# A two-stage graph attention kernel: the software-pipelined loop takes eight steps per trip in place of two

## The chip, the cores and the metric

The kernel runs on one core of one Trainium2 chip. The metric is device time in microseconds (us) of one execution; the time before is the median of three runs. Five engines run their own instruction streams and meet only through semaphores: TensorE (PE for its matmuls, PEld for its weight loads), VectorE (DVE), ScalarE (ACT), GpSimd (POOL) and SyncE (SP, which here only issues DMAs).

## The reference

Two attention layers over 128 graphs of 64 nodes, 384 features, each followed by a residual sum and a layer norm:

```
x = layernorm(x + L0(x))      # 6 heads of 64: softmax(q k^T / 8 + mask) v, then Wf
x = layernorm(x + L1(x))      # 12 heads of 32: h = x W; th = tanh(h)
                              # attn = leaky(th.w_src + (th.w_dst)^T), masked, softmax
                              # out = elu(attn h + b); gate = sigmoid(x H^T + Hb)
                              # gate * out + (1 - gate) * x
```

All of it is in fp32. The large products are made of three fp32r products each (high and low halves).

## The kernel before

The 8,192 tokens are cut into 32 chunks of 256 tokens (four graphs each). A chunk passes through five stages, and a **step** t works on five chunks at once: loads and splits for chunks t+1 and t+2, layer 0's projections and scores on chunk t, its softmax's end and the output product on t-1, layer 1's projections and logits' terms on t-2, layer 1's attention on t-3, gate, residual and last layer norm on t-4. In the code these are the guards `on(k)`, k from -2 to 4. There are 37 steps, 0 to 36; steps 0 to 5 fill the pipeline and steps 30 or later empty it.

Every engine has its own function `step(T, par, on)` in which the order of its work within a step is written out by hand, with every wait. `par` is the step's parity: buffers come in pairs and the step's parity picks one. The helper `steps` (L249) runs them: steps 0 to 5 are written out, then comes a loop (`nc.Fori`, L259) of 12 trips of two steps (6 to 29), then steps 30 to 36 are written out. In the written-out steps a semaphore is waited for with a constant. In the loop the step number is a register expression, so the values to wait for are worked out in registers at each step (`compute_val`, and the waits made by `wait`, L218, and `wait_apart`, L232). The loop has no barrier: each engine counts its own trips and branches back by itself. Only PE's loop has a hint of its back edge (`hint_back_edge`, L259), an instruction at the top of every trip that names the branch at its end.

What the prediction's steps touch:

- PE's step begins with the projections of q and k (`product`, L875 to L880, called from L919 and L920; the first product is `xh,wq_hi` at L877) and ends with the last product of layer 1's attention, `p1T,h` (L1030, 96 matmuls). A step's border on PE is the passage from L1030 to the next L877. Between them, among others, the transposes of x1 (L893) and of layer 0's probabilities (L939); L939 waits for `s_lrelu`, which the second leaky maximum on DVE (L747) raises.
- ACT's step begins with `below_zero` (L592), which waits for the end of PE's L1030 of the step before, and then `exp_below` (L598).
- DVE's step begins with `missing_edges` (L742) and then `elu` (L781), which waits for L598; behind it come L787, L747, L794, L753 and the second L747, back to back.
- SP issues all loads and stores of data. Instructions come into the engines by DMA packets of their own queues, which the profile lists as kind "instruction".

Of the kernel before, what the change touches and what calls it, by code (L numbers as in the profile page):

```python
# [6 lines left out]
def graph_attention_pair(nc, x_tok, x_feat, adj_heads, adj_nodes, wq, bq, wk, bk, wv, bv, wf, bf,  # L7
# [28 lines left out]
    CHUNKS = TOKENS // C  # L36
# [6 lines left out]
    LAST = 4  # L43
    MEMSETS, FIRST_MARKS, CONSTS = 10, 13, 15
    BIAS_LOADS = 16 * (4 + P // DH1 + 1)
    BIAS0_READY = 7

# [6 lines left out]
    with ctx:  # L56
# [161 lines left out]
        def wait(eng, s, T, on, k, per, n):  # L218

            if on(k):  # L220
                eng.wait_ge(s, upto(T, k, per, n))
# [27 lines left out]
        def steps(eng, step):  # L249

            first = LAST + 2
            end = CHUNKS - 1
            rounds = (end - first) // 2

            def exists(t):
                return lambda k: 0 <= t - k < CHUNKS
            for t in range(first):
                step(t, t % 2, exists(t))
            with nc.Fori(0, rounds, engines=[eng.engine], hint_back_edge=eng.engine == mybir.EngineType.PE) as i:  # L259
                for half in range(2):  # L260
                    step(i * 2 + (first + half), half, lambda k: True)
            for t in range(first + 2 * rounds, CHUNKS + LAST + 1):
                step(t, t % 2, exists(t))

        block = ctx.enter_context(nc.Block())
# [2 lines left out]
        def _(sp):  # L268
# [94 lines left out]
            load_weight(5, hw_t, after=3)  # L363
            load_terms()
            steps(sp, step)
            for i in range(2):
                sp.wait_ge(s_out[i], 16 * CHUNKS // 2)

        @block.gpsimd
        def _(pool):  # L370
# [45 lines left out]
            def biased_x(T, par, on):  # L416
                if on(0):
                    wait_dma(pool, s_tok_in, T, par, on, 0)
                    if not on(1):
                        pool.wait_ge(s_prep, BIAS0_READY)  # L420
                    wait(pool, s_y, T, on, 2, 2, 2)
# [53 lines left out]

            x_low(-1, 1, lambda k: k == -1)
            steps(pool, step)

        @block.scalar
        def _(act):  # L480
# [133 lines left out]
            act.wait_ge(s_bias_load, BIAS_LOADS)  # L614
            act.wait_ge(s_prep, BIAS0_READY - 1)

            def step(T, par, on):
# [39 lines left out]
                gate_out(T, par, on, 2)  # L657

            steps(act, step)

        @block.vector
# [404 lines left out]
```

## Time and profile before

| what | value |
|---|---|
| median of three runs | 963.6 us (963.29 to 964.33) |
| the profiled execution's own time | 962.95 us |
| its span, first to last instruction | 960.2 us |
| PE busy | 879.2 us, 92% of the span |
| PE weight loads busy | 803.6 us, 84% |
| DVE, ACT, POOL busy | 728.1 (76%), 620.7 (65%), 523.4 (55%) |
| granted TensorE clock, mean | 0.968 |

The span is cut by the profile into instructions with start, duration, line and the tiles they write and read (out<-in). "Idle before" is time in which an engine had nothing running ahead of an instruction, with what ended it; "issue" means that it waited for nothing that the profile shows. Steps of the loop run from 155.9 us to 813.1 us of the span. The 2.75 us between the span and the profiled execution's own time lie around the program.

### The profile page before, as it was taken

The numbers are of one execution on the slowest core, as the hardware profiler recorded it, in microseconds if no ns is written. First come the engines' busy times: TensorE is split into PE (matmuls) and PEld (weight loads), VectorE is DVE, ScalarE is ACT, GpSimd is POOL, SyncE is SP. The second block draws the span as 40 slices with busy tenths as digits, with TensorE's granted clock in tenths as the row PEclk, the third lists the DMA queues.
The fourth block names the chain that finished last, engine by engine and source line by source line (L and its number), as shares of the span: only waits on it lengthen the run. The fifth ranks groups of instructions, "written<-read, shape, count | busy, mean of one in ns | idle before, by whom it ended". The sixth has DMA issues, their size and how long they took to land. (4 is left out here: it accounts for less than half of the span.)

```text
span 960.2 us, 33474 instructions
## 1 busy us (share of the span) xinstructions
PE 879.2 (92%) x13094; PEld 803.6 (84%) x13094; DVE 728.1 (76%) x1229; ACT 620.7 (65%) x1256; POOL 523.4 (55%) x467
## 2 busy tenths in 40 slices
PE   4899999999999999999999999999999999995541
PEld 4788998989989998989999898998999899995441
DVE  2546877887988788789888887798878878886653
ACT  3445777676667776766677766676777676665442
POOL 4335555566565655665655556656565566554321
PEclk9999999999999999999999999999999999997775
DMA  7201122211111121101111111101111110000000
GB/s 208 87 22 39 42 60 58 58 57 28 32 53 56 56 56 56 55 26 33 53 56 56 56 56 56 33 27 52 56 56 56 56 56 21 25 20 22 24 22 33
DMA packets 51614, 47.40 MB, mean 49 GB/s; under 512 B 18800, under 2 KB 51440, under 8 KB 51568
## 3 DMA queue, kind: packets, MB, share of 16 engines
q1 hardware_dynamic: 51568, 46.76, 16.8%
q8 instruction: 32, 0.52, 0.2%
q14 instruction: 14, 0.11, 0.0%
HBM read 32.58 MB, written 14.16 MB: 49 GB/s over the span
## 5 line engine op out<-in xcount | busy, mean ns | idle before, releaser
L441 POOL TENSOR_TENSOR a<-a,st 128x768 f32<-128x768 f32 x64 | 114.3, 1785 | 209.0 <-DVE st L759 209.0
L781 DVE SCALAR_TENSOR_TENSOR u<-el,b_neg,pair 128x384 f32<-128x384 f32 x64 | 36.4, 611 | 93.3 <-ACT el L598 93.3
L877 PE MATMUL pair<-xh,wq_hi 128*128 128x256 f32 x288 | 88.0, 306 | 20.4 <-POOL xl L403 12.9
L503 ACT ACTIVATE qT<-pair,bq_col 128x256 f32<-128x256 f32 x96 | 45.6, 475 | 71.4 <-PE pair L879 71.4
L877 PE MATMUL pair<-x1h,hw_hi 128*128 128x256 f32 x288 | 83.0, 288 | 0.1
L877 PEld LDWEIGHTS pair<-xh,wq_hi 128*128 128x128 f32 x288 | 54.8, 190 | 31.9 <-issue 30.4
L878 PE MATMUL pair<-xl,wq_hi 128*128 128x256 f32 x288 | 81.2, 282 | 0.0
L879 PE MATMUL pair<-xh,wq_lo 128*128 128x256 f32 x288 | 81.2, 282 | 0.0
L877 PE MATMUL pair<-xh,wk_hi 128*128 128x256 f32 x288 | 81.0, 281 | 0.0
L878 PE MATMUL pair<-xl,wk_hi 128*128 128x256 f32 x288 | 80.8, 280 | 0.0
L879 PE MATMUL pair<-xh,wk_lo 128*128 128x256 f32 x288 | 80.8, 280 | 0.0
L878 PE MATMUL pair<-x1l,hw_hi 128*128 128x256 f32 x288 | 79.8, 277 | 0.0
L879 PE MATMUL pair<-x1h,hw_lo 128*128 128x256 f32 x288 | 79.7, 277 | 0.0
L877 PE MATMUL pair<-w_hi,x1h 128*128 128x384 f32 x192 | 69.8, 364 | 8.4 <-POOL x1l L436 8.4
L562 ACT ACTIVATE terms<-pair 96x256 fp32r<-96x256 f32 x32 | 12.1, 380 | 95.0 <-PE pair L1003 95.0
L877 PE MATMUL pair<-wf_hi,ch 128*128 128x384 f32 x192 | 68.4, 356 | 2.6 <-issue 2.6
L764 DVE TENSOR_REDUCE st<-a 128x12 f32<-128x768 f32 x64 | 60.6, 948 | 13.0 <-ACT a L580 12.9
L446 POOL TENSOR_TENSOR a<-a,st 128x768 f32<-128x768 f32 x32 | 47.2, 1474 | 42.5 <-DVE st L769 42.3
L753 DVE COPY_PREDICATED_SCALAR a<-no_edge,masked_val 128x768 f32 x64 | 69.9, 1092 | 0.1
L414 POOL TENSOR_TENSOR s<-s,st 128x768 f32<-128x768 f32 x32 | 56.4, 1762 | 24.8 <-DVE st L700 24.8
L877 PE MATMUL pair<-wv_hi,xh 128*128 128x384 f32 x192 | 67.7, 353 | 0.0
L878 PE MATMUL pair<-w_lo,x1h 128*128 128x384 f32 x192 | 66.0, 344 | 0.0
(128 smaller groups left out, 3092.6 us busy)
## 6 DMA issues: line engine op xcount, KB each, us to landing
xt<-x_feat SPq DMA_DIRECT2D x32, 384.0 KB, 3.5
xtok<-x_tok SPq DMA_DIRECT2D x32, 384.0 KB, 3.2
out<-res SPq DMA_DIRECT2D x32, 384.0 KB, 2.5
terms_scratch<-terms SPq DMA_DIRECT2D x96, 16.0 KB
adj<-adj_heads SPq DMA_DIRECT2D x32, 32.0 KB, 3.1
adj<-adj_nodes SPq DMA_DIRECT2D x64, 16.0 KB, 2.6
sum_left<-terms_scratch SPq DMA_DIRECT2D x64, 12.0 KB
sum_right<-terms_scratch SPq DMA_DIRECT2D x32, 24.0 KB
```

Source lines behind the costliest of these rows:

```text
L414: pool.tensor_tensor(s0_all(par), s0_all(par), stat0(par, 2), ALU.mult).then_inc(s_p0, 1)
L441: pool.tensor_tensor(a1_part(part), a1_part(part), stat1(0, part), ALU.subtract).then_inc(s_sub1, 1)
L446: pool.tensor_tensor(a1_part(1), a1_part(1), stat1(2, 1), ALU.mult).then_inc(s_p1b, 1)
L503: act.activation(qT[:, m, :], bank[1 - m % 2][:, 0:C], ACT.Identity, bias=bq_col[:, m:m + 1]).then_inc(s_qk_sb, 1)
L562: act.activation(terms[0:96, 0, :], bank[0][0:96, 0:C], ACT.Copy).then_inc(s_terms_hi, 1)
L753: dve.copy_predicated(a1[:, j, :], no_edge[:, :].unsqueeze(1).broadcast_to([P, J1 // 2, C]), masked_val[:, :].unsqueeze(2).broadcast_to([P ...
L764: dve.tensor_reduce(stat1_out(1, part), a1_part(part), AX.X, ALU.add).then_inc(s_sum1, 1)
L781: dve.scalar_tensor_tensor(tokens_of(u, g), tokens_of(el, g), b1_neg1[:, :], six(bank[2 + g]), ALU.add, ALU.max).then_inc(s_u1, 1)
L877: pe.matmul(out_ap, lh, rh, start=(k == 0), stop=False)
L878: pe.matmul(out_ap, lh, rl, start=False, stop=False)
L879: mm = pe.matmul(out_ap, ll, rh, start=False, stop=(k == KT - 1))
```

## The change

The loop's body holds eight steps in place of two, on every engine. The steps in the loop stay 6 to 29, in three trips in place of twelve; the steps written out ahead of it and behind it stay the same ones.

```diff
+    TRIP = 8
...
             first = LAST + 2
             end = CHUNKS - 1
-            rounds = (end - first) // 2
+            rounds = (end - first) // TRIP
...
             with nc.Fori(0, rounds, engines=[eng.engine], hint_back_edge=eng.engine == mybir.EngineType.PE) as i:
-                for half in range(2):
-                    step(i * 2 + (first + half), half, lambda k: True)
-            for t in range(first + 2 * rounds, CHUNKS + LAST + 1):
+                for t in range(TRIP):
+                    step(i * TRIP + (first + t), t % 2, lambda k: True)
+            for t in range(first + TRIP * rounds, CHUNKS + LAST + 1):
                 step(t, t % 2, exists(t))
```

With `LAST` 4 and `CHUNKS` 32, `first` is 6 and `end` is 31.

## Rows read from the trace of the kernel before

**Rows 1.** The page: busy time of the engines.

```profile
PE 879.2 (92%) x13094; PEld 803.6 (84%) x13094; DVE 728.1 (76%) x1229; ACT 620.7 (65%) x1256; POOL 523.4 (55%) x467
```

**Rows 2.** Windows: length, then busy us (and count) of PE, PEld, DVE, ACT, POOL.

```profile
0.00:200.00 200.00, 179.11 (x2439) 164.88 (x2441) 127.33 (x216) 117.76 (x236) 102.58 (x94) 1.00 0.25 69
265.57:320.38 54.81, 54.22 (x818) 49.60 (x819) 45.05 (x76) 38.23 (x79) 32.29 (x29) 1.00 0.17 49
```

**Rows 3.** Timeline of PE at borders of steps: start, length, line, operation [idle before].

```profile
291.60 1.17 PE L1030 MATMUL pair<-p1T,h 64*32 64x64 f32 x96
292.70 0.38 PE L877 MATMUL pair<-xh,wq_hi 128*128 128x256 f32 x1
...
318.83 1.17 PE L1030 MATMUL pair<-p1T,h 64*32 64x64 f32 x96
320.38 0.38 PE L877 MATMUL pair<-xh,wq_hi 128*128 128x256 f32 x1 [0.38 <-issue]
...
347.51 0.38 PE L877 MATMUL pair<-xh,wq_hi 128*128 128x256 f32 x1
```

**Rows 4.** Waits of PE between 210 and 812 us: total, times, longest.

```profile
PE pair L877 <- issue: 4.3, 11, 0.4
```

**Rows 5.** The instructions of L259: count, duration min/median/max in ns, first to last start.

```profile
L259 DVEq COMPARE_BRANCH  x12: 50/56/67, 208.9 to 811.6; - x12
L259 ACTq COMPARE_BRANCH  x12: 40/45/45, 209.3 to 812.1; - x12
L259 PEldq BRANCH_PREFETCH_HINT  x12: 31/31/45, 155.6 to 758.5; - x12
L259 PEldq COMPARE_BRANCH  x12: 88/223/261, 210.1 to 812.9; - x12
```

**Rows 6.** Timeline of DVE and PE in steps 292.70 and 320.38, around L939.

```profile
299.68 0.94 DVE L747 TENSOR_TENSOR a<-a,pair 128x768 f32<-128x768 f32 x1
300.77 0.58 PE L939 MATMUL pair<-ident,s 64*128 64x64 f32 x12
...
327.09 0.94 DVE L747 TENSOR_TENSOR a<-a,pair 128x768 f32<-128x768 f32 x1
328.45 0.54 PE L939 MATMUL pair<-ident,s 64*128 64x64 f32 x12
```

**Rows 7.** The page: DMA queues of instructions: packets, MB, share of 16 engines.

```profile
q8 instruction: 32, 0.52, 0.2%
q14 instruction: 14, 0.11, 0.0%
```

**Rows 8.** DMA queues from 0 to 200 us.

```profile
q8 instruction: 19, 0.31, 0.6%
q14 instruction: 8, 0.07, 0.1%
```

**Rows 9.** DMA queues from 210 to 811 us, every queue that moved something.

```profile
q1 hardware_dynamic: 31788, 29.53, 16.9%
```

**Rows 10.** DMA queues of instructions: 101.4 to 155.9, 814.5 to 815.6, 155.0 to 157.2 us.

```profile
q8 instruction: 7, 0.11, 0.8%
...
q8 instruction: 1, 0.02, 5.0%
...
q8 instruction: 1, 0.02, 4.3%
```

**Rows 11.** Timeline of PE: the starts of steps 4 and 5, ahead of the loop.

```profile
101.43 0.38 PE L877 MATMUL pair<-xh,wq_hi 128*128 128x256 f32 x1
...
128.56 0.38 PE L877 MATMUL pair<-xh,wq_hi 128*128 128x256 f32 x1
```

**Rows 12.** Timeline of ACT and DVE behind the first back edge.

```profile
210.46 1.05 ACT L592 ACTIVATE el<-pair,b_neg 128x384 f32<-128x384 f32 x2 [0.72 <-PE pair L1030]
...
212.59 1.14 DVE L781 SCALAR_TENSOR_TENSOR u<-el,b_neg,pair 128x384 f32<-128x384 f32 x2 [2.73 <-ACT el L598]
```

**Rows 13.** DMA issues: count, KB each, median us from issue to landing.

```profile
adj<-adj_nodes SPq DMA_DIRECT2D x64, 16.0 KB, 2.6
```

## The prediction

> **What bounds the kernel now.** I read the page first: PE is busy for 92% of the span, the next engine for 76% [rows 1]. Two steps of the loop, 54.81 us, hold 54.22 us of PE work [rows 2], so within the loop nothing but PE sets the pace, and only what lengthens or shortens PE's own stream counts. Then I looked for the place where PE stands still. Between 210 and 812 us PE has one group of waits: 11 gaps of together 4.3 us ahead of L877, released by nothing that the profile shows [rows 4]. The timeline puts them at every second border of two steps: at 320.38 PE has been idle for 0.38 us, at 292.70 and 347.51 not at all [rows 3]. The loop's compare-and-branch on PE runs 12 times, first at 210.1 us, last at 812.9 [rows 5], and eleven of those go back. So the 11 gaps are the back edges. The reader is to see there: L1030 starts 1.10 us ahead of the next L877 at an inner border (291.60 to 292.70), and 1.55 us ahead at a back edge (318.83 to 320.38): **a back edge costs PE 0.45 us** [rows 3]. PE's branch has a median of 223 ns, where those of ACT and DVE have 45 and 56 [rows 5].
>
> Last come the queues that bring instructions in: 32 packets on q8, 14 on q14 [rows 7]. PE starts 4,880 matmuls and weight loads in the first 200 us while q8 moves 19 packets, 257 to a packet [rows 2, 8]; that is the only engine with so many, so q8 is PE's. From 210 to 811 us no instruction packet moves at all, in eleven passes back [rows 9]. A trip of two steps (818 matmuls and 819 loads, 6.4 packets) stays inside PE once it has come, and so do the trips of the others.
>
> **The change part by part.** The written-out steps, buffers, waits, transfers and the work of each step stay; registers are worked out at every step as before. No step is moved past another, and SP and POOL issue the same in the same order. Three things differ.
>
> *Nine back edges go.* Twelve trips had 11, three have 2. On PE: 9 x 0.45 = **4.05 us less**. On the other engines a branch lies beside PE's work and I cost it at nothing.
>
> *What is late next.* A step that ends in a back edge takes 27.68 us (292.70 to 320.38), the next 27.13 (320.38 to 347.51) [rows 3]. The difference is 0.55, the branch 0.45. The rest, 0.10, is spent in a step that begins behind an inner border. There PE comes to L939 sooner, and the second L747 on DVE has only just ended: PE starts L939 0.15 us behind it in the step of 292.70, 0.42 us behind it in the step of 320.38 [rows 6]. DVE's chain up to it hangs on the end of PE's last product of the step before, so it doesn't add up over steps. After the change nine more steps begin behind an inner border: between 0 (step 4, which does so ahead of the loop, takes 27.13 us [rows 11]) and 9 x 0.10 = 0.9 us. I take **0.6 us more**, nearer to the loop's own rows.
>
> *The body no longer stays inside.* Eight steps hold four times 1,637, or 6,548 matmuls and loads, 25.5 packets; the trace shows 6.4 kept and doesn't show how many could be. I assume that 25.5 are not kept. Then instructions stream through the whole loop. That in itself costs PE nothing: step 4 streams, with 7 packets from 101.4 to 155.9 us, and takes the same 27.13 us [rows 10, 11]. At a back edge, though, the head of the trip has to come again. No row shows a jump to code that is not there. The bounds: below, 0, if the hint at the top of each trip [rows 5], which only PE has, lets the head be fetched ahead of the branch. Above, the fetch behind the loop's last branch: at 812.9 PE leaves the loop, and the next q8 packet lies between 814.5 and 815.6 us and takes 5.0% of 16 x 1.1, 0.88 us [rows 5, 10]. It starts some 1.7 us after the branch, so it has landed 2.6 us after it; a 16 KB transfer of SP's also needs 2.6 us from issue to landing [rows 13]. A gain is excluded. So 0 to 2.6 us at each of two back edges. One packet is fetched per 257 instructions, so the fetch runs little ahead of the code, and L1030's 96 matmuls with their loads pass in 1.17 us [rows 3]; a hint that is used only when the last packet of the trip is entered gives a head start of about 1.1 us. I take 2.6 less 1.1, 1.5 us each, **3.0 us more**.
>
> The other engines have no hint. ACT branches at 209.3, 0.8 us ahead of PE, and its first work in the trip waits for PE until 210.46 [rows 5, 12]; with the 0.27 us that L939 has to spare behind a back edge [rows 6], 1.4 us are covered. An instruction packet on q14 takes 0.1% of 16 x 200 us over 8, some 0.4 us [rows 8]; starting as late as PE's, it lands 2.1 us after the branch, so up to 0.7 us would show each time, but PE's own wait at the same place covers that. I cost it at nothing; if PE doesn't wait, it is 0 to 0.7 us twice. DVE branches at 208.9 and its first urgent work, L781, starts at 212.59 [rows 5, 12]: over 3 us of cover, nothing. On leaving the loop the hint is wrong, as today, and today's fetch there stops nobody: nothing.
>
> Sum: -4.05 + 0.6 + 3.0 = -0.4 us. The profiled execution's 962.95 us (span 960.2 and 2.75 around it) becomes 962.5. It stands 0.65 us under the median of the runs, 963.6, so I forecast **963.2 us**. A difference of 0.2%, 1.9 us, is about what a measurement of this kernel can tell from none.
>
> The row first: in the trace PE's packets are 0.52 MB in 32, 16 KB each, those of q14 0.11 MB in 14, 8 KB each [rows 7]. The Trainium skill, "Runtime: NRT & Kernel Launch", section "Instruction fetch mechanics", says that instruction memories are refilled in 16 KiB blocks in sequence, that PE's holds 128 KiB and the others' 32, and that a taken branch to a block outside the window forces a fetch before execution goes on. The trace agrees on PE's block and not on q14's; that only two blocks are kept, as the page also has it, the 6.4 packets re-run eleven times contradict. By that rule each back edge pays a whole fetch, the upper bound above: -4.05 + 0.6 + 5.2 = +1.8 us, 965.4.
>
> **The rivals.**
>
> *Faster: the head is there in time.* Either the hint fetches it early, or 25.5 packets are kept after all. For it: the hint is there, and a fetch needs only 2.6 of a trip's 217 us. Against: 257 instructions per packet, one packet after the other, speak for a fetch one packet ahead and no more. PE pays 0.45 us per back edge as now. Time: 963.6 - 3.45 = 960.2; with ACT's 0.7 twice, 961.6. Chance 0.33.
>
> *Slower: the fetch begins at the branch and meets SP's loads.* Place: PE's first L877 of a trip. SP issues the next chunk's loads just there; at 155.0 to 157.2 us, the same place in a step, a q8 packet took 4.3% of 16 x 2.2, 1.5 us in place of 0.88 [rows 10]. If the hint doesn't help, the head lands 1.7 + 1.5 = 3.2 us after the branch, 6.4 for two: -4.05 + 0.6 + 6.4 = +3, 966.6 us. It decides from 2.7 us per back edge on ((3.45 + 1.9) / 2). For it: nothing on PE covers a late head, as even today's branch shows 11 times [rows 4]. Against: the hint, and that q8's mean from 0 to 200 us is 0.6% of 16 x 200 over 19, 1.0 us [rows 8]. Chance 0.15.
>
> *No change that can be measured*: each back edge waits between 0.8 and 2.6 us. Chance 0.52, and the likeliest.
>
> **How the numbers follow.** The forecast of 963.2 is the middle case's; its own range is 961.7 to 965.5. Eight times in ten: from 960.2, the faster rival without ACT's share, to 966.0, short of the slower rival's end. Faster by over 0.2% 0.33, within 0.2% 0.52, slower 0.15.
>
> **What the changed profile would show.** Two gaps ahead of L877, some 219 us apart, in place of 11, and steps of 27.1 to 27.2 us elsewhere. On q8 some 50 packets more, spread evenly over the loop. At the two back edges a gap of about 1.9 us on PE with a q8 packet inside it. If these gaps are 0.4 us, the faster rival is right; if a packet starts more than 1.5 us behind the branch and the gap is over 3 us, the slower one. If q8 stays without packets from 210 to 811 us, the body is kept and my third part is wrong. Gaps on PE elsewhere in the loop, with a packet in them, would make streaming itself the cost, which I hold to be nothing.

## The result and the profile after

The changed kernel takes 971.11 us (median of 6 runs, 970.24 to 974.3), the kernel before 963.63 us beside it: a ratio of 1.0084, 95% interval 1.0066 to 1.0102. That is slower by 7.5 us (0.8%), and outside the range on record, whose upper end was 966.0. The profiled run is the longest of the six, 974.3 us with a span of 972.4, at a mean granted clock of 0.955; the other five have 0.959 to 0.962. Sums below are made against the profiled run.

All lines of the code behind the new constant have moved down by one: L877 is now L878, L1030 is L1031, L592 is L593. Waits of PE between 210 and 824 us, which answer to [rows 4]:

```profile
PE pair L878 <- issue: 7.3, 2, 3.7
```

Two gaps in place of 11, as forecast, but of 3.7 us each. PE's timeline at the first back edge, with the borders ahead of it and behind it, which answers to [rows 3]:

```profile
346.94 0.39 PE L878 MATMUL pair<-xh,wq_hi 128*128 128x256 f32 x1
...
373.01 1.17 PE L1031 MATMUL pair<-p1T,h 64*32 64x64 f32 x96
377.85 0.58 PE L878 MATMUL pair<-xh,wq_hi 128*128 128x256 f32 x1 [3.67 <-issue]
...
409.05 0.39 PE L878 MATMUL pair<-xh,wq_hi 128*128 128x256 f32 x1
...
436.23 0.39 PE L878 MATMUL pair<-xh,wq_hi 128*128 128x256 f32 x1
```

Read the differences between the starts. The step that ends in the back edge takes 377.85 - 346.94 = 30.91 us, the one behind it 409.05 - 377.85 = 31.20, and the next 27.18. The first extra is the gap. The second is not: nothing waits there. Its first matmul takes 0.58 us where others of its kind take 0.39. The windows show why (columns as in [rows 2]: length, busy us of PE, PEld, DVE, ACT, POOL, granted clock, DMA share, GB/s):

```profile
350.00:373.00 23.00, 22.89 (x293) 20.95 (x291) 21.00 (x35) 16.14 (x34) 12.83 (x12) 1.00 0.09 24
376.50:386.80 10.30, 8.95 (x37) 8.30 (x38) 5.34 (x8) 4.71 (x8) 0.10 (x1) 0.52 0.32 88
387.00:397.00 10.00, 10.00 (x169) 9.48 (x169) 7.11 (x11) 7.00 (x16) 6.54 (x4) 1.00 0.01 2
602.00:612.30 10.30, 9.07 (x37) 8.41 (x38) 5.36 (x8) 4.49 (x8) 0.00 (x0) 0.51 0.25 81
```

At each pause TensorE falls to half its clock, 1.2 in place of 2.4 GHz, for 10.24 us by the clock's record; the first 1.0 and 1.1 us of that still lie in the pause. In the half-clock stretch PE's timeline has the matmuls of the projections 0.21 us apart (378.44, 378.65, 378.86), behind it 0.12 (387.12, 387.23, 387.35). In both windows of [rows 2] the clock is 1.00.

The loop's branches, which answer to [rows 5], count, duration min/median/max in ns, first to last start:

```profile
L260 ACTq COMPARE_BRANCH  x3: 40/45/45, 373.2 to 823.6; - x3
...
L260 PEldq COMPARE_BRANCH  x3: 88/3487/3507, 374.0 to 824.4; - x3
```

On PE the two branches back take 3.5 us where they took 0.22; the one that leaves the loop takes 88 ns as before. The DMA queues between 374.40 and 376.00 us:

```profile
q1 hardware_dynamic: 306, 0.38, 66.7%
q8 instruction: 1, 0.02, 5.9%
```

One packet of q8, 5.9% of 16 x 1.6 = 1.51 us, amid loads that hold the engines for 67%. It starts 0.47 us behind the branch at 373.97 and lands 1.98 us behind it, and the branch ends 1.53 us after that. At the second back edge it starts 0.61 us and lands 2.11 us behind the branch, which ends 1.37 us later. The page's queue rows, against [rows 7]:

```profile
q8 instruction: 109, 1.79, 0.8%
q14 instruction: 51, 0.42, 0.1%
```

In the profiled runs the 24 steps of the loop take 668.0 us against 657.2, +10.8. By the timeline: 24 steps at 27.17 are 652.1, which is 5.1 less than before (the back edges gone); two steps with a pause, 30.91 + 30.89 - 2 x 27.17 = 7.5 more; two steps behind a pause at half the clock, 31.20 + 31.06 - 2 x 27.17 = 7.9 more. Together +10.3; the other 0.5 is spread over single steps of up to 27.39. The spans differ by 12.2: the last 1.4 lie outside the loop, 0.7 ahead of it and 0.7 behind it; ahead of it, at 45.7 us, the clock is at half for 3.41 us, which the trace of before does not show. If the pauses are as long in the other runs, the median's +7.5 leaves some 5 us for the clock, an estimate that fits the higher mean clocks of those runs.

### The profile page after: what moved, and what is told of

It is laid out like the page before. It is cut to its first block and busy times, and to the rows that moved or that the text cites. A ratio compares the mean times of both kernels' runs of the same rounds, so it can differ in the third digit from the quotient of the medians.

```text
span 972.4 us, 33216 instructions
## 1 busy us (share of the span) xinstructions
PE 889.0 (91%) x13094; PEld 812.9 (84%) x13094; DVE 731.8 (75%) x1229; ACT 622.3 (64%) x1256; POOL 527.5 (54%) x467
## 5 line engine op out<-in xcount | busy, mean ns | idle before, releaser
L878 PE MATMUL pair<-xh,wq_hi 128*128 128x256 f32 x288 | 89.9, 312 | 23.5 <-POOL xl L404 13.0
L504 ACT ACTIVATE qT<-pair,bq_col 128x256 f32<-128x256 f32 x96 | 45.7, 476 | 79.2 <-PE pair L880 79.2
L878 PEld LDWEIGHTS pair<-xh,wq_hi 128*128 128x128 f32 x288 | 56.3, 196 | 34.9 <-issue 32.5
L878 PE MATMUL pair<-x1h,hw_hi 128*128 128x256 f32 x288 | 83.0, 288 | 0.1
L878 PE MATMUL pair<-xh,wk_hi 128*128 128x256 f32 x288 | 82.5, 286 | 0.0
L878 PE MATMUL pair<-w_hi,x1h 128*128 128x384 f32 x192 | 69.8, 363 | 8.7 <-POOL x1l L437 8.7
L563 ACT ACTIVATE terms<-pair 96x256 fp32r<-96x256 f32 x32 | 12.2, 380 | 94.7 <-PE pair L1004 94.7
L878 PE MATMUL pair<-wf_hi,ch 128*128 128x384 f32 x192 | 69.1, 360 | 2.6 <-issue 2.6
L748 DVE TENSOR_TENSOR a<-a,pair 128x768 f32<-128x768 f32 x64 | 60.3, 943 | 10.0 <-ACT a L576 10.0
L878 PE MATMUL pair<-wv_hi,xh 128*128 128x384 f32 x192 | 67.7, 353 | 0.0
```

Source lines behind the costliest of these rows:

```text
L504: act.activation(qT[:, m, :], bank[1 - m % 2][:, 0:C], ACT.Identity, bias=bq_col[:, m:m + 1]).then_inc(s_qk_sb, 1)
L563: act.activation(terms[0:96, 0, :], bank[0][0:96, 0:C], ACT.Copy).then_inc(s_terms_hi, 1)
L748: dve.tensor_tensor(a1_half(part), a1_half(part), logits(part), ALU.max).then_inc(s_lrelu, 1)
L878: pe.matmul(out_ap, lh, rh, start=(k == 0), stop=False)
```

## The experiments

Theory A: eight steps are not kept in PE, the head of the trip (its first instructions) is fetched behind the branch, PE stands still, and the pause lowers the clock. Against it stand: instructions that stream through the whole loop cost the time, the other engines' heads do, or the clock falls for another reason. Each edit starts from the changed kernel.

**No loop at all: e1_unrolled.**

```diff
-            rounds = (end - first) // TRIP
...
-            with nc.Fori(0, rounds, engines=[eng.engine], ...) as i:
-                for t in range(TRIP):
-                    step(i * TRIP + (first + t), t % 2, lambda k: True)
-            for t in range(first + TRIP * rounds, CHUNKS + LAST + 1):
+            for t in range(first, CHUNKS + LAST + 1):
                 step(t, t % 2, exists(t))
```

> All 37 steps are written out, no loop on any engine, so no back edge and constant waits; instructions stream through the whole run, some 105 packets on q8. Theory A (a jump to code that is no longer inside costs, streaming doesn't): 11 x 0.45 us less than before and a few hundredths per step more, 959 us, PE steps of 27.1 to 27.2 us throughout, no gap ahead of the first q product. Rival B (streaming through the loop costs by itself): 971 us or more, as after.

955.26 us (955.06 to 955.57), ratio to before 0.9928, interval 0.9912 to 0.9945: faster than both kernels. Windows and queues from 210 to 811 us:

```profile
210.00:811.00 601.00, 598.62 (x9087) 548.20 (x9074) 476.16 (x840) 424.05 (x866) 352.33 (x310) 1.00 0.18 52
```

```profile
q8 instruction: 73, 1.20, 0.8%
```

PE is busy for 598.6 of 601 us while 73 packets stream in, and no step from 6 to 29 takes more than 27.23. So streaming costs nothing, and the jump back is what the loop's cost hangs on. The time is 3.7 us under the 959 expected: these 24 steps take 650.9 us, 27.12 each against the changed kernel's 27.17. The edit also leaves out the loop's register work, and its share was not measured by itself.

**Whose head? e3_pe_only8 and e4_others8.** Eight steps per trip on PE alone, and on all but PE; the rest keep two.

```diff
+            trip = TRIP if eng.engine == mybir.EngineType.PE else 2    # e3; e4: 2 on PE, TRIP on the rest
-            rounds = (end - first) // TRIP
+            rounds = (end - first) // trip
...              # the body and the steps behind the loop take trip in place of TRIP likewise
```

> Eight steps per trip on PE alone, two on the others. If PE's own fetch is what holds it: a branch of 3.5 us on PE at two places as after, 967 to 973 us. If the fetches of the others, which have no hint, hold it (their first work in the trip comes 2.6 us late after the change): branches of 0.45 us, 960 to 961 us.

> Eight steps per trip on ACT, DVE, POOL and SP, two on PE. If PE's own fetch is the cost: PE keeps its eleven 0.45 us branches; at two of them ACT and DVE come 2.6 us late, of which 1.4 us is covered, so about 1.2 us twice, 964 to 966 us. If the others' fetches are the cost: 971 us or more.

e3: 973.17 us, ratio 1.0111 (1.0094 to 1.0128). e4: 966.41 us, ratio 1.0044 (1.0027 to 1.006). Branches of PE and waits of PE from 150 to 820 us, first e3:

```profile
L261 PEldq COMPARE_BRANCH  x3: 88/3798/4217, 374.3 to 823.9; - x3
...
PE pair L879 <- issue: 8.7, 3, 4.5
```

then e4:

```profile
L261 PEldq COMPARE_BRANCH  x12: 80/216/261, 211.3 to 817.3; - x12
...
PE pair L879 <- issue: 4.2, 11, 0.4
PE pair L941 <- DVE a L749: 2.6, 2, 1.4
```

PE's long branches come with PE's long trip alone, and the halved clock with them (e3: two stretches of 6.83 us). PE's code is that of the changed kernel, but in e3 the packet starts later, 0.93 and 1.86 us behind the branch in place of 0.47 and 0.61, and the branches take 3.8 and 4.2 us; why it starts later was not found. In e4 PE is back at 11 short gaps, as in [rows 4], and two steps take 28.69 and 28.66 us where 27.13 is usual: ACT's first instruction comes 2.6 to 2.7 us behind its branch and its first work 2.8 to 2.9, where the kernel before has 1.1 to its first work, and PE waits for DVE's chain behind it at what was L939. So the others' late heads cost 1.5 us per back edge as soon as PE itself is not late.

**Half the length: e2_trip4.** TRIP = 4, five back edges.

> Four steps per trip, six trips, five back edges with a body of 13 packets. Theory A (each back edge to code not kept costs 3.7 us of standing still and, at some of them, 4 us of half clock): 963.6 - 6 x 0.5 + 5 x 3.7 = 979 us without any half clock, 999 with it at all five. Rival B (cost by streaming): the same stretch streams as with eight, so 971 us. Rival C (13 packets are still kept): 961 us and no q8 packets inside the loop.

972.71 us, ratio 1.0113 (1.0096 to 1.013). The expectation missed: with five back edges theory A in its plain form wants more than that. PE's branches:

```profile
L260 PEldq COMPARE_BRANCH  x6: 88/357/392, 264.3 to 817.1; - x6
```

The trip, 3,386 instructions of PE, is not kept either (76 packets of q8 in the loop), but here the packet starts some 4.1 us ahead of the branch. What each of the five back edges costs is 0.6 to 0.7 us at PE's border and the others' late heads, 1.1 to 1.4 us in the step behind. Another 6 us lie at the exit, where the hint names a branch that is not taken: the fetch of what follows starts 1.6 us behind the branch, PE pauses for 2.9 us, the clock falls for 6.83 us, and the step takes 33.14 us. So with four steps the hinted packet comes in time, and with eight it does not. The difference that I could name was the slot of the branch, its place within its packet of 256 instructions: about 246 with four steps, about 42 with eight. These slots are inferred, from the instructions counted between the starts of the packets.

**Is it the hint? e5_trip4_no_hint.**

```diff
-    TRIP = 8
+    TRIP = 4
-            with nc.Fori(..., hint_back_edge=eng.engine == mybir.EngineType.PE) as i:
+            with nc.Fori(..., hint_back_edge=False) as i:
```

> Four steps per trip as in e2_trip4, but with no hint on PE: five back edges whose head nobody asks for ahead of the branch. Theory (the hint works, and did so with four steps because the branch lies late in its 256-instruction packet): every back edge then pays the whole fetch behind the branch, so PE's compare-and-branch takes 3.5 us or more in place of 0.35 to 0.39, and the clock halves behind each as it did with eight steps: 5 x (3.2 + 3 to 4) less what ACT's late head cost there already (5 x 1.1) = +26 to +31 us on the 972.7 of e2_trip4, 990 to 1004; without the wrong hint at the exit some 6 us less, 984 to 998. Rival (the hint does nothing; with four steps the head was still kept, or the fetch starts with the branch in any case): PE's branches stay at 0.35 to 0.39 us and the time at 972.7, or 967 if the step behind the exit gets shorter.

994.21 us, ratio 1.0331 (1.0314 to 1.0348). PE's branches, and its waits from 150 to 820 us:

```profile
L260 PEldq COMPARE_BRANCH  x6: 82/4130/4426, 264.7 to 843.8; - x6
...
PE pair L878 <- issue: 21.5, 5, 4.5
```

Without the hint every back edge pays: the head's packet starts 1.6 to 2.0 us behind the branch, the branch takes 4.0 to 4.4 us, and the clock falls behind all five (3.41 to 10.24 us). The hint was worth 3.8 us per back edge on the branch alone. It does something with eight steps too: there the packet starts 0.47 and 0.61 us behind the branch, over 1 us sooner than here, but not soon enough (in e3, hinted too, 0.93 and 1.86). The queues between 266.30 and 267.30 us, behind the branch at 264.71, hold the packet of the first back edge:

```profile
q8 instruction: 1, 0.02, 5.5%
```

**The place of the branch: e7_slot100, e10_slot11.** Only the place where PE's loop lies in its instruction memory moves: the branch comes to about slot 209 and 120 of its packet. PE then enters the loop by a jump.

```diff
             with nc.Fori(0, rounds, ..., hint_back_edge=eng.engine == mybir.EngineType.PE,
+                         head_slot={eng.engine: 100} if eng.engine == mybir.EngineType.PE else None) as i:    # e10: 11
```

> Eight steps per trip on every engine as in the changed kernel; only the place of PE's loop in its instruction memory is moved, so that the branch back lies at about slot 209 of the 256 of its packet in place of about 42. Theory (the hinted fetch starts when the packet that holds the branch is entered, so the head start is what PE does between that and the branch): the fetch now has 167 instructions' time more and the two branches take under 1.5 us in place of 3.5; nothing stands still long enough for the clock to halve; what stays is ACT's late head, 1.1 to 1.5 us per back edge as in e4_others8. Sum: 955.3 (written out) + 5 x 0.45 or less for entry and exits + 2 x 1.5 + 2 x 0.5 = 959 to 963 us. Rival (the stall belongs to the jump over a long distance, or the hint is not heeded with eight steps): branches of 3.5 us and two dips of the clock stay, 968 to 972 us.

> e7_slot100 with PE's loop placed so that its branch lies at about slot 120 of the 256 of its packet, between the changed kernel (about 42, the packet with the head starts 0.5 to 0.6 us behind the branch, branch of 3.5 us) and e7_slot100 (about 209, packet 3.0 us ahead, branch of 0.37 us). Theory (the fetch starts at a fixed point behind the entry into the packet that holds the branch): the packet starts 0.6 to 2 us ahead of the branch, the two branches take 1 to 2.5 us, and the time lies 1 to 8 us over e7_slot100, 967 to 974 us, by how far the clock falls behind a pause of that length. Rival (what helped in e7_slot100 was the jump into a fresh packet at the loop's entry, not the branch's place): branches of 0.37 us again and 966 us; or, if only the last slots count, 3.5 us and 974.

e7: 966.47 us, ratio 1.0041 (1.0026 to 1.0056), above the 959 to 963 expected. e10: 972.29 us, ratio 1.0103 (1.0085 to 1.0121). PE's branches of e7 (the longest is the jump into the loop) and of e10:

```profile
L260 PEldq COMPARE_BRANCH  x4: 88/364/2490, 155.5 to 817.9; - x4
```

```profile
L260 PEldq COMPARE_BRANCH  x4: 88/2990/3155, 156.3 to 824.4; - x4
```

In e7 both branches back take 0.36 us, and the queues between 375.45 and 376.75 us, 3 us ahead of the branch at 378.58, hold the packet that comes at 374.4 in the changed kernel:

```profile
q8 instruction: 1, 0.02, 5.5%
```

The windows of e7 behind the jump into the loop and behind the first back edge:

```profile
159.80:166.60 6.80, 6.80 (x30) 6.14 (x29) 3.66 (x5) 3.08 (x5) 0.00 (x0) 0.50 0.18 58
376.50:386.80 10.30, 9.35 (x161) 8.62 (x160) 5.51 (x9) 7.11 (x14) 4.02 (x3) 1.00 0.43 132
```

The pause and the halved clock are gone from the back edges, and have come to the new jump at the entry, whose two steps take 30.17 and 30.13 us. In place of 27.2 each, that is 6 us, and accounts for the distance to what was expected; I had costed the entry at 0.45. In e10 the packet starts 0.05 and 0.31 us behind the branch, not 0.6 to 2 ahead; the time lies within what was expected, the packet doesn't. e10 has the jump at the entry too and still pays, so it is the slot, and not that jump, that helped e7. How the slot acts is argued, not shown. The last 192 instructions of a trip, L1031's 96 matmuls and their loads, pass in 1.0 us, those ahead of them in some 60 ns each. If the fetch starts as PE enters the packet, it gains under 1 us where the packet begins within these 192, and more the further ahead of them it begins. At slot 246 that works out as 54 x 0.06 + 1.0 = 4.2 us ahead of the branch, and e2 has 4.1; at slot 209 it works out as 2.0, and e7 has 3.0. So either the inferred slots or the assumed start of the fetch are off.

**The hint on the others too: e8_slot100_hints, e11_first4_hints.** e8 is e7 with the hint on every engine. e11 has the hint on every engine too and no placement; two more steps stand ahead of the loop, which then has one back edge.

```diff
-            first = LAST + 2
+            first = LAST + 4          # e11
-            with nc.Fori(..., hint_back_edge=eng.engine == mybir.EngineType.PE) as i:
+            with nc.Fori(..., hint_back_edge=True) as i:
```

> e7_slot100 with the hint on every engine in place of PE alone. Theory (ACT and DVE are late at a back edge because their heads are fetched behind the branch, first work 2.4 to 2.9 us after it): with a hint their heads come earlier and the steps behind the two back edges, 28.7 us in e4_others8, become 27.2 to 27.6: 1 to 2.5 us under e7_slot100, 958 to 961 us. Rival (their branches too lie early in a packet, or the hint does nothing on them): the same as e7_slot100 within 0.7 us.

> Eight steps per trip, two more steps written out ahead of the loop, so that the loop makes two trips in place of three and has one back edge, and the hint on every engine. No placement by hand and so no jump at the entry: by the count of instructions PE's branch then falls at about slot 196 of its packet. Theory: the one back edge costs what it did in e8_slot100_hints, 0.65 us on PE and 0 to 0.6 us in the step behind it, with a branch under 0.5 us and no dip of the clock there; the exit, where the hint is wrong, 0.1 to 1 us; sum 955.3 + 1 to 3 = 956 to 958.5 us. Rival (the loop itself, not its back edges' late heads, costs the time): half or more of the way back to the changed kernel, 962 us or more.

e8: 973.46 us, ratio 1.013 (1.0101 to 1.0158), from 968.93 to 978.25 and so the most scattered; its expectation missed. ACT behind the first back edge:

```profile
376.58 1.05 ACT L594 ACTIVATE el<-pair,b_neg 128x384 f32<-128x384 f32 x2 [0.72 <-PE pair L1032]
```

ACT is ready 0.4 to 0.5 us behind its branch and waits for PE again, by the same 0.72 us as in [rows 12]; the steps behind the two back edges take 27.77 and 27.13 us (e7: 28.64 and 28.53). That part holds. But the jump at the entry stays, and behind the exit, where now every hint names a branch that is not taken, ACT and DVE are late and one step takes 30.97 us (e7: 27.60). The three longer runs have a mean granted clock of 0.959 to 0.960, the traced one 0.968; a fall of the clock behind the entry, which the traced run does not have, would fit, but no trace shows it.

e11: 963.98 us, ratio 1.003 (1.0017 to 1.0043), against 956 to 958.5 expected; the rival of that expectation had 962 or more. PE's branches:

```profile
L260 PEldq COMPARE_BRANCH  x2: 88/1500/2912, 426.9 to 648.0; - x2
```

The one back edge takes 2.9 us, its packet starts 0.40 us behind the branch. So the late head that was to be avoided was there, and the rival's cause, a cost of the loop besides late heads, is not borne out. The slot that I had worked out, 196, was wrong, since steps ahead of the loop have fewer register instructions than steps in it; counted, it is about 180, within the last 192. In the profiled run, 961.05 us, the clock stays at full behind this pause; the other seven runs take 962.4 to 967.2.

**Does standing still alone lower the clock? e9_hold.** The kernel with no loop, and a wait that holds PE at the head of two steps:

```diff
+                if T in (14, 22):
+                    pe.wait_ge(s_u1, 2 * T - 6)
```

> The written-out kernel (e1_unrolled, 955.26 us, no loop and no fetch behind a branch), with one wait added on PE at the head of steps 14 and 22: it holds PE until DVE has ended a later part of its chain, so that PE stands still some 3.4 us twice with no branch and no jump. Theory (standing still by itself makes the granted clock fall): two stretches of about 7 to 10 us at half the clock behind the two holds, the steps there some 30 to 31 us behind a border of 3.5 us: 955.3 + 2 x 3.4 + 2 x 3 to 4 = 968 to 970 us. Rival (the clock falls because of the fetch or the branch, not of standing still): no stretch at half the clock there, 955.3 + 2 x 3.4 = 962 us.

967.53 us, ratio 1.0043 (1.0026 to 1.006). PE's waits from 150 to 820 us, and the windows behind the two holds:

```profile
PE pair L874 <- DVE u L778: 6.4, 2, 3.2
```

```profile
375.70:385.90 10.20, 8.87 (x37) 8.21 (x38) 5.00 (x7) 3.18 (x6) 0.69 (x1) 0.50 0.23 70
386.20:397.00 10.80, 10.80 (x175) 10.29 (x174) 8.31 (x13) 7.64 (x17) 7.67 (x5) 1.00 0.01 2
601.00:604.40 3.40, 3.19 (x15) 3.19 (x16) 1.18 (x2) 0.00 (x0) 0.00 (x0) 0.50 0.45 130
```

There is no branch and no jump, and the clock falls the same way. The time is a little under the 968 to 970 expected. The steps behind take 30.98 us with 10.24 us at half the clock and 28.56 with 3.41, where 27.13 is usual: a pause of 3.3 us was followed by a second loss of 3.85 and of 1.43 us.

## Why the prediction was wrong

*What bounds the kernel.* Held for the changed kernel: what lengthened PE's own stream counted, and it did so with the long trip on PE alone (e3).

*Nine back edges go, -4.05; what is late next, +0.6.* Both held to 0.8 us. Inner steps take 27.17 us, between the 27.13 and 27.23 that the two bounds of the second term give. Together they were -3.45 for nine edges; measured are -5.1 for all eleven, of which nine elevenths are -4.2. Without a loop the whole comes to -7.0 us (e1, 955.26, beside 962.24 of the kernel before).

*The body is not kept, streaming costs nothing.* Held: between 210 and 823 us 76 packets of q8 move where none did, and e1 shows streaming without a gap. Only their number, "some 50 packets more", was miscounted: the page has 109 against 32. Two further passes of 25.5 make 51, but the first pass grows too, from 6.4 packets to 25.5.

*1.5 us more at each of two back edges.* This is the step that failed, twice over.

First its size. Over an inner border the stall is 3.7 us, where the forecast had 0.45 + 1.5. The start of the fetch was about right: an unhinted start 1.7 us behind the branch less a head start of 1.1 gives 0.6, and 0.47 and 0.61 were measured. That was luck in part. The 1.1 was the time of L1031's matmuls, as though a packet began with them; by the counts it begins some 42 instructions ahead of the branch, within them. Two things behind the start were mis-sized. The packet takes 1.51 us amid SP's loads, where 0.88 was used, so it lands 2.0 and 2.1 us behind the branch and not 1.5. And I let PE go on when the packet lands, but the branch ends only 1.5 and 1.4 us later (1.45 and 1.44 in e10, 1.36 in e11, 1.39 to 1.63 in e5). Together that is 1.8 us per back edge, once the usual branch's 0.22 us is not counted twice. The upper bound of 2.6 us was therefore no bound: it was read at the loop's exit [rows 10], where the landing could be seen and the going on could not, because nobody waited.

Second, what a pause sets off. No term stood for TensorE's clock, though the sum was about pauses. Two steps at half the clock for 10.24 us cost 7.9 us in the profiled run and some 5 in the median, more than the error in the pauses. e9 shows it with no fetch behind a branch, and its first hold, also with 10.24 us at half the clock, costs 3.85 us behind the pause, as the changed kernel's pauses do (4.03 and 3.89). In the loop the profile of before could not show a fall, since PE's pauses there were 0.4 us. But it shows the clock low at both ends. Behind PE's first wait, 12.95 us, the first matmuls start 0.21 us apart and from 18.85 us on 0.12; and where the pipeline empties PE waits up to 4.0 us at a time and the mean granted clock is 0.86 from 850 to 900 us. These rows of the kernel before were a reason to give the clock a term:

```profile
PE pair L939 <- DVE a L747: 4.0, 1, 4.0
...
850.00:900.00 50.00, 38.11 (x615) 33.91 (x613) 33.25 (x62) 28.83 (x58) 22.00 (x23) 0.86 0.08 23
```

By its own terms the sum becomes -5.1 + 7.5 + 5.1 = +7.5 us on the median, with the last term worked out from the rest.

*The other engines, nothing.* Held in the changed kernel, and for the reason given: PE's own wait covers them. With that cover gone (e4) they cost 1.5 us per back edge and not "0 to 0.7". DVE's head too came late, its L743 in the changed kernel by 2.6 us, which the row on L781 had not shown; which of the two engines sets the 1.5 us was not separated.

*The loop's exit, nothing.* Held with eight steps. With four (e2) the same hint costs 6 us there.

*The rivals.* The slower one had the place and the meeting with SP's loads right: a packet of 1.51 us, as it said. Its start 1.7 us behind the branch was not there (0.47 and 0.61), so its 3.2 us came near the branch's 3.5 by luck: a start over 1 us too late stood in for the 1.4 to 1.5 us from the landing to going on. It lacked the clock, which is about the distance from its 966.6 to 971.1. The faster rival's early fetch exists, with 0.36 us in e2 and e7, but not with the branch where the changed kernel has it; the hint was weighed without asking where in its packet the branch stands.

The Trainium skill, "Runtime: NRT & Kernel Launch", section "Instruction fetch mechanics", has a taken branch out of the window force a fetch before execution goes on. The trace agrees, 3.5 us with a packet inside it; e2 shows that a hint can hide it, 0.36 us. The 965.4 us worked out by it ahead of the result was low, since its price per fetch was the 2.6 us bound and it had no term for the clock. The Trainium skill, "TensorE: Matmul & The Clock Gate", section "HAM oscillation — how this bites in real kernels", describes waits that put the engine back to the lower clock so that the work behind them starts slow. The trace agrees, a granted clock of 0.52 and 0.51 behind the two pauses.

## What to carry to other kernels

Price a pause of the engine that sets the pace as the pause and what follows it: here 3.7 us of standing still cost about as much again at half the clock in the traced run, and by the estimate above some two thirds as much in the median run. A body that no longer stays inside its engine is harmless while it runs straight, and dear at the branch back: either keep the trip small enough to stay, or write all steps out (955.3 us here, the best of all versions), and count a hint as worth something only after seeing in the trace that its packet starts ahead of the branch.

## What the runs showed of the hardware that was not expected

- Between the landing of an instruction packet and the end of PE's branch that waited for it lie 1.35 to 1.63 us, at all 15 such branches in seven kernels.
- Moving PE's loop within its instruction memory changes what the hint is worth (e7 against e10). With the branch at about slot 42, 120, 180, 209 and 246, all inferred, the packet with the head starts 0.5 to 0.6, 0.05 to 0.3 and 0.4 us behind the branch, then 3.0 and 4.1 us ahead of it, and the branch takes 3.5, 3.0, 2.9, 0.36 and 0.36 us. The slot is not all: e3, at about 42 like the changed kernel, has 0.9 and 1.9 us behind the branch and branches of 3.8 and 4.2 us.
- By the waits of PE: at pauses of 1.4 us and less no fall of the clock shows in any loop here. At pauses of 2.7 to 4.5 us, at the loops' entries, back edges and exits and at e9's holds, it fell to half for 3.41, 6.83 or 10.24 us, and at two of them (e8 at its entry, 3.0 us, and e11, 3.1 us) not at all. A pause of 2.6 us in the filling pipeline is followed by 3.41 us at half the clock in every trace but that of the kernel before. Why it differs among alike pauses stays open.
